# Closing the block of engine programs without the drain of GpSimd's descriptor queues

**Profiler page.** How to read it: one execution, slowest core, us unless ns; L and a number is a source line. 1 busy time by engine, 2 the same in 40 slices (tenths; PEclk the granted TensorE clock), 3 DMA queues, 4 the chain that set the end, 5 groups by cost and what they waited for, 6 DMA issues and landing times.

```text
span 433.8 us, 10528 instructions
## 1 busy us (share of the span) xinstructions
PE 397.2 (92%) x2483; PEld 334.4 (77%) x2484; DVE 213.3 (49%) x582; ACT 206.8 (48%) x452; POOL 250.9 (58%) x247
## 2 busy tenths in 40 slices
PE   7977779789899999999999999999999999999950
PEld 6644447468788888888888888888888888888850
DVE  2554998899344434434443443444344344434430
ACT  1569877546633473356247332742357336433210
POOL 3115679693696389539728952595339926952111
PEclk9998998899999999999999999999999999999995
DMA  8970026404355225524612551164114631111111
GB/s 276 401 289 25 26 83 230 131 2 139 123 169 175 48 47 196 134 37 148 191 25 53 190 136 35 25 201 138 25 27 119 195 72 25 25 27 17 23 19 15
DMA packets 19439, 46.19 MB, mean 106 GB/s; under 512 B 2304, under 2 KB 13696, under 8 KB 16320
## 3 DMA queue, kind: packets, MB, share of 16 engines
q1 hardware_dynamic: 11632, 35.18, 23.3%
q0 software_dynamic: 6528, 9.09, 11.8%
q10 hardware_dynamic: 1248, 1.57, 1.0%
HBM read 37.10 MB, written 9.00 MB: 106 GB/s over the span
## 4 chain that ended last, share of the span: by engine, by line
PE 70%; POOL 5%; DMA 5%; issue 2%; ACT 2%; DVE 1%; POOLq 0%; DVEq 0%
PE att L1084 21%; PE sc L1062 20%; PE misc L1062 10%; PE qbank L1062 10%; PE pT L1072 6%; DMA rows_scratch<-x 3%; POOL dn L491 2%; PE att L1008 2%; DMA out<-xT_all,index_out 1%; ACT gu L682 1%; POOL dn L422 1%; DMA xT_all<-rows_scratch,index_in 1%; POOL xT_all L509 1%; POOL route L469 0%; POOL out L567 0%
## 5 line engine op out<-in xcount | busy, mean ns | idle before, releaser
L567 POOL DMA_INDIRECT out<-xT_all,index_out x34 | 54.6, 1605 | 110.1 <-DVE xT_all L1378 99.9
L1084 PE MATMUL att<-dn,hT 128*128 x816 | 113.7, 289 | 1.5 <-DVE xT_all L1378 1.5
L1084 PEld LDWEIGHTS att<-dn,hT 128*128 128x128 f32 x816 | 101.5, 190 | 1.7 <-issue 1.7
L1062 PE MATMUL sc<-gu,xT 128*128 x408 | 102.1, 399 | 0.0
L1062 PEld LDWEIGHTS sc<-gu,xT 128*128 128x128 f32 x408 | 74.2, 188 | 14.7
L1062 PE MATMUL misc<-gu,xT 128*128 x204 | 80.4, 394 | 2.9 <-DVE xT L1348 1.6
L1062 PE MATMUL qbank<-gu,xT 128*128 x204 | 80.1, 392 | 0.0
L416 POOL TENSOR_TENSOR gu<-wraw,gu 128x2048 f32 (+1 forms) x14 | 64.5, 4624 | 1.6 <-issue 1.5
L1355 DVE TENSOR_TENSOR xT_all<-xT_all,sc 128x512 f32<-128x512 f32 x34 | 23.4, 688 | 82.9 <-ACT xT_all L766 82.9
L766 ACT ACTIVATE xT_all<-misc 128x512 f32<-128x512 f32 x34 | 20.3, 597 | 71.1 <-PE qbank L1062 71.0
L1355 DVE TENSOR_TENSOR xT_all<-xT_all,qbank 128x512 f32<-128x512 f32 x34 | 23.4, 688 | 59.4 <-ACT xT_all L766 59.4
(11 more groups left out here) (202 smaller groups left out, 470.3 us busy)
## 6 DMA issues: line engine op xcount, KB each, us to landing
wraw<-in_gu SPq DMA_DIRECT2D x16, 1024.0 KB, 5.4
wraw<-in_dn SPq DMA_DIRECT2D x8, 1024.0 KB
x<-in_x SPq DMA_DIRECT2D x8, 266.0 KB, 11.6
xT_all<-in_xT SPq DMA_DIRECT2D x4, 512.0 KB, 11.3
out<-x SPq DMA_DIRECT2D x8, 256.0 KB, 2.9
rows_scratch<-x SPq DMA_DIRECT2D x3, 532.0 KB, 3.5
out<-xT_all,index_out POOLq DMA_INDIRECT x34, 3.9
rows_scratch<-x SPq DMA_DIRECT2D x2, 266.0 KB, 4.2
```

What stands on the lines that cost most here:

```text
L567: nc.gpsimd.indirect_dma_start(out=out_d, out_offset=bass.IndirectOffsetOnAxis(ap=index, axis=0), in_=y[:, r, :], in_offset=None, compute_ ...
L1062: mm = nc.tensor.matmul(bank[2 * hf + n][:, :], xT[:, par, xp, k, :], gu_part(where, wp, k * 2 * I + col, HALF), start=(k == 0 and xp == 0 ...
L1084: mm = nc.tensor.matmul(bank[6][:, 0:D], hT[:, hf, hp, j * P:(j + 1) * P], dn_part(where, wp, (hf * JH + j) * D, D), start=(hf == 0 and j ...
```

**Old kernel.**

- median of 3 runs: 439.52 us (437.49 to 441.31)
- span of the profiled execution, first to last instruction: 433.8 us
- TensorE busy in the span: 397.2 us (92%)
- GpSimd (POOL) busy: 250.9 us (58%)
- VectorE / ScalarE busy: 213.3 us (49%) / 206.8 us (48%)
- mean granted TensorE clock: 0.976
- indirect scatters to `out` (L567): 34, mean 1605 ns of issue, median 3.9 us from issue to landing

**Task.**

```python
x = x + tanh(g_xattn) * cross_attention(layernorm(x), ctx_1024)   # 16 query heads, 4 key heads of 16
# mixture of experts: E = 8 experts, inner width I = 1024, the best 2 for each token
n = layernorm(x)
probs = softmax(n @ gate_w.T)
w, idx = top_k(probs, 2);  w = w / w.sum(-1)
for e in range(8):
    g, u = split(n @ gate_up_proj[e].T)
    acc += combine[:, e] * (silu(g) * u @ down_proj[e].T)
x = x + tanh(g_ffn) * acc
```

**Patch.**

```diff
-        block = ctx.enter_context(nc.Block())
+        block = ctx.enter_context(nc.Block(no_gpsimd_drain=True))
```

**After the run.** Faster: a run takes 1.1% less time than it did.

The changed kernel takes 433.87 us (median of 9 runs, 430.82 to 435.35), the kernel before 438.0 us (median of 9 runs, 436.25 to 441.31). The ratio is 0.9885, with a 95% interval of 0.9858 to 0.9912: about 5.0 us less (0.0115 x 438.0), between 3.9 and 6.2 us. The ratio is over all the runs; the two medians by themselves lie 4.1 us apart, which is 0.9%. The profiled execution has a span of 428.8 us and took 430.82 us itself; it is the quickest of the nine.

A forecast was written before the change was run, and what follows sets the result against it. TensorE was taken to bound most of the kernel, and a chain on GpSimd alone its end. Removing the drain takes 5.4 us off the timed 439.5 us, giving 434.1 us, between 432.0 and 438.3 us.

The forecast's parts named there:

- the mechanism that the prediction had read from the rows of before: End of kernel: GpSimd's drain, 5630 ns from 428.0 us, lies wholly on the path, with no transfer left beside it.
- work that the drain waits for: End of kernel: unspecified work behind GpSimd's drain, possibly still unfinished when the program ends; no size of its own given.
- The strongest way to no gain: Behind the last instruction: execution's end waits for the unfinished work; span shrinks, time stays about 439.5 us; no separate chance given.
- about 5.7 us above the span: Outside the span: the timed runs lie about 5.7 us above it, a part taken as unchanged by the change.
- what is left behind GpSimd's raise of `all_landed`: Closing barrier: semaphore exchange of 0.1 to 0.2 us, perhaps a 173 ns plain drain; end at 428.2 or 428.4 us.
- the base: Whole kernel: the time before the change, 439.5 us, from which the drop was subtracted; its three runs spread almost 4 us.
- The forecast drop of 5.4 us: End of kernel: span falls from 433.8 to 428.2 or 428.4 us, by 5.4 to 5.6 us; 5.4 was used.
- the forecast 434.1 us: Whole kernel: predicted time after the change, 439.5 less 5.4 us, 1.2% less; range 432.0 to 438.3 us.
- the gain is over 1%: Whole kernel: faster by over 1% with chance 0.62, within 1% with 0.34, slower by over 1% with 0.04.

**Why the prediction was right, and which terms of it were off.**

**The main cause.** The kernel got 1.15% faster (0.9 to 1.4%) because one instruction left the path that sets its end: the drain of GpSimd, 5630 ns, which began when the last scatter had landed and which all other engines awaited. With this one instruction put back by hand, and the new form of the barrier kept, the time was again that of the kernel before (437.29 against 436.33 us, ratio 1.0025, interval 0.9989 to 1.0061), and the drain lasted 5630 ns again. That is the mechanism that the prediction had read from the rows of before: the drain starts right behind the landing, the releasing semaphores come right behind the drain, and no transfer runs beside it.

**What the drain does.** The prediction spoke of work that the drain waits for and left open what it is. Its length follows the indirect DMAs that GpSimd has issued since its last drain, and the time spent doesn't pass by itself beforehand. With GpSimd left to rest for 9.6 us between the last landing and a drain put back by hand, the drain took 5630 ns as without the rest; a second drain right behind the first took 40 ns. Behind 68 indirect DMAs (34 scatters, 34 gathers) a drain took 5630 ns, behind the 34 gathers alone, with the scatters left out, 2852 ns, and behind the last 7 of the 68, with another drain put in behind the first 61, 641 ns. Less the 40 ns, that is 82, 83 and 86 ns for each. The drain behind the first 61 fits as well: it took 5.1 us from the moment the engine had nothing else left. The packets of the transfers don't set the price: a gather is 48 of them and a scatter 144, at about the same 82 ns. All of these DMAs move 128 rows of about 1 KB, so whether the count of DMAs, of rows or of bytes sets it isn't settled, nor what GpSimd does in those 83 ns.

By the Trainium skill's page "Perfetto Trace Analysis", section "Sequencer-only Instruction (DRAIN, etc)", the window reported for such an instruction begins when its semaphores are satisfied and ends with its execution. The trace agrees: where GpSimd rested while VectorE made eight fills, the drain's window began at 438.2 us, when the last fill had ended (437.25 + 0.91), and was 5630 ns long. What is queued on the engine ahead of the drain lies within the window, though: the drain in mid-kernel, behind the first 61 indirect DMAs, was reported with 11973 ns, of which 6.9 us passed while GpSimd still finished earlier instructions (376.0 to 382.88 us).

**The rival that fell.** The strongest way to no gain that the prediction named was that the drain's work would be done behind the last instruction instead, with a shorter span and the same time. It would show as a longer rest of the time behind the span. That rest is 2.0 to 2.1 us in every run of the changed kernel (430.82 against a span of 428.8 us in the profiled one) and 1.8 to 1.9 us in the runs of the kernel before. It is 2.1 us with the drain put back by hand too, so the added 0.2 us don't come from the drain's work; what is left that differs is the other way to close the block.

**The terms that were off.** First, the prediction took the timed runs to lie about 5.7 us above the span. They lie about 2 us above it. The 5.7 us were the distance between the median of three runs and the span of another execution, which was quicker (about 435.7 us by an estimate, its span of 433.8 us and the 1.9 us); the span itself moves by several us from run to run, as the mean granted clock of TensorE does (428.8 us at 0.981, 433.3 us at 0.966 in the changed kernel). The sum survived this because it took the difference of two spans off the median and never used the distance itself. Second, what is left behind GpSimd's raise of `all_landed`, the semaphore that says that the last scatter has landed, was put at 0.3 to 0.5 us (427.9 to 428.2 or 428.4) and measured 0.7 us (428.1 to 428.8). With GpSimd's drain gone, the last to arrive is SyncE: it waits for `all_landed`, branches at 428.3 us, has its own drain at 428.5 us, and then the semaphores go round until 428.7 us. Before, all of that but the last step lay under the drain. Third, the base: the kernel before has a median of 438.0 us with nine runs, not 439.52 us as with three. The forecast drop of 5.4 us stands against 5.2 us in the tail behind the raise of `all_landed` (5.9 us before, 0.7 us after) and against 5.0 us by the ratio (3.9 to 6.2).

**What was luck.** That the forecast 434.1 us lies within 0.3 us of the measured 433.87 us is luck: its base of 439.5 us was 1.5 us too high, its drop of 5.4 us was 1.3 us larger than the 4.1 us between the two medians, and the two errors all but cancel. What bears the prediction out is the tail of the trace and the drain put back, not this number. Whether the gain is over 1%, which the prediction held for likelier than not, stays open too: the interval goes from 0.9 to 1.4%.

**What to carry to other kernels.**

Look at the last microseconds of the span in the instructions that aren't counted as busy. In this kernel a drain of GpSimd at the end cost about 83 ns for each indirect DMA of 128 rows issued since its last drain, and it was paid in full on the path because GpSimd awaited the last landing first. It could go because the program itself awaits every transfer: the scatters by the semaphore `y_added`, on which GpSimd waits, and each gather by its consumers. What else the drain may be good for, no run shows. Where it has to stay, an extra drain in a stretch in which GpSimd has slack took most of the price off the end (641 ns were left of 5630), and a drain ahead of the wait for the last landing took 1.0 us off the tail (8.9 against 9.9 us from the last scatter's start to the end, one run each).

**What the runs showed of the hardware that was not expected.**

- GpSimd's drain is not a fence of fixed length. It took 40 ns directly behind another, 174 ns at the opening of the program, and behind indirect DMAs about 83 ns more for each. Four kernels with a drain behind the last landing, one execution of each in the profile, gave 5630 ns for the same 68 of them.
- Rest doesn't shorten the drain: 9.6 us of it between the last landing and the drain left it at 5630 ns.
- The drain doesn't hold its work back until the last transfer has landed. With the drain ahead of the wait for the last landing, the scatter landed 1.7 us into it, and it took 5708 ns; 1.7 us of waiting and then 5630 ns would have been 7.3 us. Whether it awaits that landing later on isn't shown, as the work for the other 67 indirect DMAs (5.5 us at 82 ns each) covers the 1.7 us. The Trainium skill's page "Perfetto Trace Analysis", section "DMA Instruction — SWDGE (GPSIMD)", says that the reported end of such a DMA is when its descriptors are made, not when the data has moved; the trace agrees (1.57 us reported, 3.8 us from issue to landing for the last scatter of the changed kernel).
